# Shared-expert tiles 7 to 24 as loops on TensorE, ScalarE and VectorE instead of unrolled programs

## The diff under test

TensorE's 18 steps (the down-projection of tile n with the up-projection of tile n + 3, n = 7 to 24) become a loop of three passes with six tiles each. ScalarE's SiLUs of tiles 10 to 24 become five passes of three; those of tiles 6 to 9 and 25 stay unrolled. VectorE's steps 6 to 23 become three passes of six; 24 and 25 stay unrolled. The instructions on the data and their order are the same. In a loop the semaphore values waited for and the tile's index are computed from the pass counter; buffers are fixed by the place in the pass. EARLY is 4, FIRST 28, PEEL 6.

```diff
--- before.py
+++ after.py
@@ -254,6 +254,8 @@
 
         def early_unit(u):
             return isinstance(u, int) and u < 2
+
+        TURN = 6
 
         def place_of(n):
 
@@ -984,9 +986,16 @@
             down(EARLY + 2, 0, E)
             shared_up(EARLY + 4, 0)
             shared_up(EARLY + 5, 1)
-            for n in range(EARLY + 3, FIRST - 3):
-                down(n, n % 2, E)
-                shared_up(n + 3, (n + 3) % 2)
+            with pe.Fori(0, (FIRST - EARLY - 6) // TURN) as i:
+                for k in range(EARLY + 3, EARLY + 3 + TURN):
+                    n = i * TURN + k
+                    pe.wait_ge(sem("f_g"), i * TURN + at(k) - EARLY)
+                    pe.wait_ge(sem("f_y"), i * TURN + at(k) - 2)
+                    for c in range(CH):
+                        last = nc.tensor.matmul(ps_y[k % 2], gT[place_of(k)][:, c, :], wdn_sb[:, E, c, :],
+                                                start=(c == 0), stop=(c == CH - 1))
+                    last.then_inc(sem("f_down"), 1)
+                    up(n + 3, place_of(k + 3), wup_sb[:, E, :], hT_all[:, i * TURN + (k + 3), :])
             down(FIRST - 3, (FIRST - 3) % 2, E)
 
             def to_hT(s, p):
@@ -1268,7 +1277,15 @@
             for n in range(EARLY, EARLY + 2):
                 silu(n, n % 2)
                 y_out(n - 2, n % 2)
-            for n in range(EARLY + 2, FIRST - 2):
+            for n in range(EARLY + 2, EARLY + 6):
+                silu(n, place_of(n))
+            with act.Fori(0, (FIRST - EARLY - 8) // 3) as i:
+                for k in range(EARLY + 6, EARLY + 9):
+                    act.wait_ge(sem("f_gate"), i * 3 + at(k))
+                    act.wait_ge(sem("f_down"), i * 3 + at(k) - 3)
+                    nc.scalar.activation(gT[place_of(k)][:].rearrange("p c q -> p (c q)"), ps_gate[place_of(k)][:, 0:CH * P],
+                                         ACT.Silu).then_inc(sem("f_act"), 1)
+            for n in range(EARLY + 6 + (FIRST - EARLY - 8) // 3 * 3, FIRST - 2):
                 silu(n, place_of(n))
 
             def tile_weights(s, p):
@@ -1671,7 +1688,11 @@
                                          e1["ctiles"][:, :].unsqueeze(1).broadcast_to([P, SLOTS, E]), ALU.is_ge))
             link(nc.vector.tensor_reduce(se_f[:], se_cmp[:], AX.X, ALU.add))
             nc.vector.tensor_scalar(slot_expert[:], se_f[:], float(E - 1), None, ALU.min).then_inc(sem("experts"), 1)
-            for n in range(PEEL, FIRST - 2):
+            with dve.Fori(0, (FIRST - 2 - PEEL) // TURN) as i:
+                for k in range(PEEL, PEEL + TURN):
+                    gated(i * TURN + (k + 1), place_of(k + 1))
+                    shared_row(i * TURN + (k - 1), (k - 1) % 2)
+            for n in range(PEEL + (FIRST - 2 - PEEL) // TURN * TURN, FIRST - 2):
                 b_step(n, n)
 
             def routed_in(s, p, landed):
```

## What the kernel has to compute

```python
x = x + attn(layernorm(x))              # 16 heads, q = k = v = projection
x = x + cross_attn(layernorm(x), ctx)   # 16 heads, no projections
h = layernorm(x)
shared = (silu(h @ sw1.T) * (h @ sw3.T)) @ sw2.T         # all tokens, inner width 352
probs = sigmoid(clip(h @ router_w.T + bias, -50, 50))    # 7 experts
p, sel = top_1(probs)
switched = p * swiglu(h, expert sel)                     # one of 7 experts for each token
tw = clip(0.5 + p + 1e-8, 0.5, 2.0)
out = x + 0.5 / tw * shared + switched / tw
```

## Where the time went without the edit

| what | value |
|---|---|
| time, median of 3 runs | 431.81 us (431.27 to 434.27) |
| time of the profiled execution | 431.46 us |
| its span in the profile | 429.5 us |
| PE (TensorE matmul) busy | 405.9 us, 95% |
| DVE (VectorE) busy | 300.9 us, 70% |
| ACT (ScalarE) busy | 302.2 us, 70% |
| POOL (GpSimd) busy | 283.1 us, 66% |
| instructions in the profile | 16,185 |
| PE busy in 280 to 290, 290 to 300, 300 to 310 us | 7.96, 7.85, 9.37 us |
| granted TensorE clock in the same three stretches | 1.00, 0.66, 1.00 of full speed |

### Its profile

The page is one execution under the profiler, slowest core; times in us unless marked ns, Lnnn a source line. Parts: engine busy times, 40 slices in busy tenths (PEclk is TensorE's granted clock), DMA queues, the critical chain, the costliest instruction groups (busy, mean ns, idle before and its releaser), DMA issues.

```text
span 429.5 us, 16185 instructions
## 1 busy us (share of the span) xinstructions
PE 405.9 (95%) x5545; PEld 314.2 (73%) x5546; DVE 300.9 (70%) x789; ACT 302.2 (70%) x685; POOL 283.1 (66%) x470
## 2 busy tenths in 40 slices
PE   8879999999999999999999898987999999999996
PEld 5555666666666666666665676977988999999996
DVE  5538999989999988999998787933334444444444
ACT  7867999989999988999998775311213566666641
POOL 8557788888888877888888523475664363444451
PEclk9989999999999999999999999996999999999999
DMA  6154556565669787776553400022122355530001
GB/s 110 33 73 59 89 80 93 78 100 81 103 120 161 132 147 138 125 126 100 78 70 37 42 2 2 8 81 73 69 72 74 85 132 139 139 93 26 28 31 51
DMA packets 175315, 35.21 MB, mean 82 GB/s; under 512 B 145475, under 2 KB 172742, under 8 KB 175248
## 3 DMA queue, kind: packets, MB, share of 16 engines
q1 hardware_dynamic: 70576, 21.56, 23.9%
q10 hardware_dynamic: 101856, 6.68, 15.0%
q0 software_dynamic: 2816, 6.10, 4.1%
HBM read 20.86 MB, written 15.67 MB: 85 GB/s over the span
## 4 chain that ended last, share of the span: by engine, by line
PE 68%; DMA 12%; DVE 5%; issue 4%; ACT 4%; SPq 3%; another core or an unknown queue 2%; POOL 1%; ACTq 0%; DVEq 0%; POOLq 0%
PE psum L862 16%; PE psum L661 11%; PE psum L652 11%; PE psum L956 8%; PE psum L673 6%; DMA attention_out<-on_s 4%; DMA orow<-attention_out 3%; DMA ring<-sorted_rows 3%; SPq L198 3%; PE psum L683 2%; PE psum L795 2%; PE psum L756 2%; PE psum L640 2%; PE psum L751 1%
## 5 line engine op out<-in xcount | busy, mean ns | idle before, releaser
L1560 DVE TENSOR_TENSOR gT<-gT,psum 128x384 f32<-128x384 f32 x66 | 36.5, 553 | 75.6 <-PE psum L862 43.1
L1246 ACT ACTIVATE gT<-psum 128x384 f32<-128x384 f32 x70 | 33.6, 487 | 57.6 <-PE psum L862 38.1
L476 POOL TENSOR_TENSOR k_s<-pT,hmask_sb 128x1024 f32<-128x1024 f32 x32 | 60.9, 1904 | 6.5 <-ACT pT L1118 6.4
L613 POOL DMA_INDIRECT out<-yrow,token x38 | 37.0, 975 | 41.3 <-DVE yrow L1695 26.8
L956 PE MATMUL psum<-wdn_sb,gT 128*128 (+1 forms) x420 | 59.6, 279 | 3.6 <-DVE rows_all L1574 2.7
L862 PE MATMUL psum<-fhT,wtile 128*128 128x128 f32 x456 | 57.2, 275 | 0.4 <-ACT wtile L1277 0.4
L956 PEld LDWEIGHTS psum<-wdn_sb,gT 128*128 128x128 f32 x420 | 53.0, 194 | 5.7 <-issue 5.3
L862 PE MATMUL psum<-hT_all,wup_sb 128*128 128x128 f32 x384 | 50.9, 281 | 4.6 <-issue 3.3
L862 PEld LDWEIGHTS psum<-fhT,wtile 128*128 128x128 f32 x456 | 53.9, 192 | 0.6 <-ACT wtile L1277 0.6
L1343 DVE TENSOR_REDUCE mx_s<-psum 128x16 f32<-128x1024 f32 x33 | 40.4, 1223 | 17.5 <-PE psum L652 16.3
L862 PEld LDWEIGHTS psum<-hT_all,wup_sb 128*128 128x128 f32 x384 | 47.4, 197 | 5.1 <-issue 3.9
(11 more groups left out here) (193 smaller groups left out, 877.4 us busy)
## 6 DMA issues: line engine op xcount, KB each, us to landing
sorted_rows<-nowhere_row SPq DMA_DIRECT2D x38, 130.0 KB, 4.1
ring<-sorted_rows SPq DMA_DIRECT2D x30, 130.0 KB
wup_sb<-in_wup SPq DMA_DIRECT2D x7, 352.0 KB, 3.3
orow<-attention_out SPq DMA_DIRECT2D x31, 64.0 KB
ring<-in_ctxv ACTq DMA_DIRECT2D x60, 32.0 KB, 3.7
cross_keys<-in_ctxk ACTq DMA_DIRECT2D x14, 128.0 KB, 3.5
ring<-cross_keys SPq DMA_DIRECT2D x112, 16.0 KB
rows_all<-in_x ACTq DMA_DIRECT2D x10, 128.0 KB, 3.9
```

Of the source, the lines that this page charges most:

```text
L476: nc.gpsimd.tensor_tensor(k_s[:], pT[:].rearrange("p (b k) -> p b k", b=NB).unsqueeze(2).broadcast_to([P, NB, HG, S]), hmask_sb[:, 0:HG].u ...
L613: pool.indirect_dma_start(out=out, out_offset=bass.IndirectOffsetOnAxis(ap=token[p][:, 0:1], axis=0), in_=yrow[p][:, :], in_offset=None, b ...
L1560: nc.vector.tensor_tensor(g, g, ps_up[k][:, 0:CH * P], ALU.mult).then_inc(sem("f_g"), 1)
```

## Timing with the edit

Change in run time: +0.7%.

The changed kernel took 436.79 us (median of 11 runs, 434.60 to 440.75); the kernel before, timed beside it, 434.27 us (11 runs, 431.27 to 437.12). The ratio is 1.007 with a 95% interval of 1.0039 to 1.010. In a second comparison later the same two kernels stood at 1.0042 (1.0012 to 1.0072). So the change makes the kernel slower by 0.4 to 0.7%, where 424.5 us and a gain were forecast.

A forecast was written before the change was run, and what follows sets the result against it. TensorE was taken as the limit, at 2.01 us a shared tile. Loops were to remove code waits: 4.5 us of the first pass plus 2.4 us later, 6.9 us gained, for 424.5 us, range 420 to 429.5.

The forecast's parts named there:

- the 11.3 us that TensorE loses over tiles 7 to 24: Shared tiles' down-projections, tile 7 to 24: 45.5 us for 34.2 of work; the 11.3 lost read as waits for code.
- TensorE's work limits the shared tiles at 2.01 us each: Shared tiles: TensorE should be the limit at 2.01 us a tile, a cost routed tiles reach with no visible gap.
- the two groups that were added up: TensorE's matmuls for one tile: twelve up and six down, 1.34 and 0.67 us, 2.01 together.
- The holes look like engines without instructions: Unrolled shared tiles: VectorE idles 5.13 us and ScalarE 5.18 with work due, read as waits for code; TensorE then waits.
- Half of the first pass's 8.9 us, and all of the later 2.4: Looped shared tiles: first-pass code is still new, so 4.5 us goes there; later passes' 2.4 goes; 6.9 gained.
- the scatters only cap the gain: GpSimd's 32 scatters for 20 tiles make 2.0 us a tile, TensorE's pace, capping the gain close to full size.
- The way to the other side, a refetch at each turn: ScalarE's five passes each end in a 5.18 us hole, 2.0 hidden: 15.9 for 11.3, about 437; slower over 1%: 0.07.

## Review

### Why the prediction was wrong

The forecast was 424.5 us and a gain of 6.9 us (431.81 less 6.9 would be 424.9). The measured time is 436.79 us, 2.5 us above the kernel before in the same comparison.

**The main cause.** The loops brought no gain because the 11.3 us that TensorE loses over tiles 7 to 24 are not waits for code. TensorE's signals to ScalarE and VectorE arrive late while GpSimd scatters rows to HBM one after another, every 1.26 us. With those scatters held back until the row of shared tile 24 was done, the same 17 tiles took 34.17 us (45.52 before) unrolled, and 34.17 us looped. Loops take away something that cost nothing; what little the change lost, 0.4 to 0.7%, is looked at last.

**That TensorE's work limits the shared tiles at 2.01 us each: right as a bound.** It is what they run at when the signals are on time. That 45.5 us were taken for 34.2 us of work was read rightly too. The routed tiles, named as the example of this pace, follow each other every 2.12 us (361.89 to 364.01 us in the kernel before): 0.11 us of a transpose comes on top of the two groups that were added up.

**"The holes look like engines without instructions", so waits for code: the step that failed.** It rested on idle times of 5.13 us (VectorE) and 5.18 us (ScalarE), the second put down to nothing named. An idle time with no releaser says only that the profile has no punctual one. Two things in the trace of before spoke against code. First, ScalarE runs one semaphore wait and one ACTIVATE for a tile, two instructions in 2 us, which makes it a poor candidate for a shortage of code. Second, three engines were stopped together and went on together, at 294.0, 305.1, 314.4 and 323.6 us, each time in a pause of GpSimd, 1.3 to 2.1 us after its last scatter. The last of these restarts, in the timeline of the kernel before:

```profile
323.65 0.35 DVE L1574 SCALAR_TENSOR_TENSOR rows_all<-psum,r_c,rows_all 128x128 f32<-128x128 f32 x1 [2.20 <-remote]
323.72 0.87 ACT L1246 ACTIVATE gT<-psum 128x384 f32<-128x384 f32 x2 [3.87 <-PE psum L862]
324.14 0.91 PE L956 MATMUL psum<-wdn_sb,gT 128*128 128x128 f32 x6 [0.94 <-DVE rows_all L1574]
324.27 0.96 POOL L595 DMA_INDIRECT sorted_rows<-rows_all,place  x1 [1.95 <-DVE rows_all L1574]
```

VectorE and ScalarE started here 0.03 and 0.02 us after signals of TensorE were recorded (323.62 and 323.70 us). The sequencers were not starved; they stood at a wait. And from 284 to 295 us, across the longest hole, not one packet of instructions moved. Of the code the Trainium skill says in "Runtime: NRT & Kernel Launch", "Instruction fetch mechanics", that a sequencer streams it ahead and that crossing a block is "mostly hidden". The runs agree: with the scatters away the 17 tiles took 34.17 us both times, though three packets of 16 KB of instructions moved in them unrolled and one looped.

**Half of the first pass's 8.9 us, and all of the later 2.4: mis-sized, as both stand on the failed step.** Of the 11.3 us lost before, 8.9 fell on the first six of the tiles and 2.4 on the other eleven. In the trace of the changed kernel the first pass lost 7.2 us (19.3 for six tiles of 2.01) and the later ones 4.0 us (26.1 for eleven). Had code been the cause as the forecast took it, the later passes, whose code was there, would have run clean. The sum of both is 11.2 us, nearly as before.

**That the scatters only cap the gain.** The prediction priced them as GpSimd's own time, 2.0 us a tile, and found them just able to keep pace. They do more: they hold TensorE's signals back, the tiles fall behind, GpSimd then has no row to send and pauses, and in the pause the signals come through. From the first scatter's start to the last one's of the 40 it took 61.2 us before and 64.4 us after (61.9 in a second trace of the changed kernel), for 50 us of scatters.

**The way to the other side, a refetch at each turn: not what happened.** It gave about 437 us, and that the measured 436.79 lies beside it is chance. The looped part took 45.41 us against 45.52 and not some 4.6 us more, and with scatters held back the looped kernel has no hole at any turn.

**The loss of 0.4 to 0.7% (1.8 to 3.0 us): not settled.** TensorE's loop alone stood at 0.9998 (0.9970 to 1.0026), the other two loops alone at 1.0030 (1.0003 to 1.0057), with intervals that overlap. With the scatters held back the looped and the unrolled kernel were at 1.0891 and 1.0890 of the kernel before. So it seems to belong to ScalarE's and VectorE's loops under the scatters, but no single stretch carries it in repeated traces. The 15.78 us from tile 0 to tile 7 were 14.97 in the next trace, and delaying the first scatter brought 14.42, with a longer looped part (47.20 us) behind it. Of the 5.7 us between the two profiled spans, 2.7 lie ahead of the first shared tile, where the program is the same. That part varied from 263.99 to 268.86 us over the ten traces, with no order by form (264.2 and 265.9 us in the looped kernel with late scatters, 265.8 with TensorE's loop alone).

How a scatter holds up a signal of TensorE was not isolated: GpSimd's work in writing descriptors, or the writes of these transfers, or something else. Traffic as such is not enough: from 20 to 260 us of the kernel before the DMA engines were busier (58%, 91 GB/s) than under the scatters (22%, 72 GB/s), and 0% of TensorE's signals were late. The Trainium skill ("DMA: Bandwidth & Descriptors", "SWDGE vs HWDGE vs iDMA") says that GpSimd writes the descriptors of such transfers into rings in SBUF; no run here shows whether that is the way.

### What to carry to other kernels

Before idle time is read as a wait for code, look at whether several engines stop and restart together, and what a further engine did at the moment of the restart. Compare when the signal arrived with when its matmul is said to have ended. And take the suspected neighbour away in one run: a single line that held the scatters back showed both that they cost 11 us in the overlap and that unrolled code cost nothing. Held back like this the kernel is 8.9% longer in all, so the line is a test and no remedy. An overlap that looks free by busy times (GpSimd at 2.0 us a tile beside TensorE at 2.01) may slow the other engine's signals.

### What the runs showed of the hardware

- Indirect stores from GpSimd at one in 1.26 us delayed about half of TensorE's semaphore signals by more than 0.5 us (53% of the recorded ones before the change, 49% after), and single ones by over 3 us. The delay set in about 3 to 6 us after the stores had started again, and ended 0.5 to 2.0 us after the last one. VectorE's and ScalarE's signals stayed at a median of 0.01 us. In the routed tiles, with one such store in 2.12 us, TensorE's signals were on time in the median again (0.01 us from 380 to 420 us).
- TensorE itself stumbles in that state: it issued single matmuls about 0.7 us apart (at 291.76, 292.49 and 293.21 us before, at 290.08 and 290.79 after), and none so in the same tiles with the scatters held back. Its granted clock fell in the same hole: 1.00 from 280 to 290 us and 0.50 (the lower of its two levels, 1.2 GHz) from 290 to 300 in the changed kernel, after it had idled 1.36 us up to 288.65 and while its sequence was broken by pauses. With the scatters held back the clock stayed at 1.00 from 280 to 320 us. The windows of the changed kernel and then of the unrolled one with late scatters (from:to, length, busy us and instructions of PE, PEld, DVE, ACT and POOL, clock, DMA share, GB/s):

```profile
280.00:290.00 10.00, 8.27 (x72) 7.84 (x70) 3.85 (x11) 1.63 (x4) 7.68 (x8) 1.00 0.25 87
290.00:300.00 10.00, 7.70 (x32) 7.16 (x33) 2.35 (x6) 1.75 (x4) 5.02 (x6) 0.50 0.16 55
```
```profile
280.00:290.00 10.00, 10.00 (x92) 10.00 (x91) 5.69 (x16) 2.92 (x6) 0.00 (x0) 1.00 0.01 2
290.00:300.00 10.00, 10.00 (x92) 10.00 (x92) 4.53 (x10) 2.45 (x5) 0.00 (x0) 1.00 0.00 0
```

- A loop of six tiles on TensorE, with the address of the moving operand and the awaited counts computed from the pass counter, ran at the same 2.01 us a tile as unrolled code.
